# Two local transformers: q turned before the down projection, squares from the SBUF copy, the clip on ScalarE, table loads and row norm moved

## The chip, the cores and the metric

The kernel runs on all eight cores of one Trainium2 chip. Every core executes the same program on its share of the data. A core has five engines that run their own instruction streams and meet only at semaphores: TensorE (PE in the rows, its weight loads PEld), VectorE (DVE), ScalarE (ACT), GpSimd (POOL) and SyncE (SP, which issues DMAs). The metric is the device time in microseconds (us) of the slowest core, as a median of several executions.

## The reference

The whole program is a sequence of eight sublayers with a layer norm behind each. Two of them, `L0_ffn` and `L3_ffn`, are small local transformers, and only these two are touched. One layer of them computes (cut; `L0_ffn` has 2 layers, 8 heads, window 64; `L3_ffn` has 6 layers, 16 heads, window 32; the width is 128 and a head has 64 columns):

```python
qkv = shift_tokens(x) @ Wqkv
q, k, v = jnp.split(qkv, 3, -1)
q = l2norm(q) * qs                # t / max(norm(t), 1e-12)
k = l2norm(k) * ksc
q = q * cos * scale + rotate_half(q) * sin * scale
k = k * cos * inv + rotate_half(k) * sin * inv
x = local_attention(q, k, v) @ Wo + x     # softmax over a window and the one before it
h = shift_tokens(x)
h = (h - mu) / jnp.sqrt(var + 1e-05) * g + bln
a, gate = jnp.split(h @ W1 + b1, 2, -1)
x = a * gelu(gate) @ W2 + b2 + x
```

## The kernel before

Each local transformer is one phase, `local_transformer_phase`. In the names of the trace the first is `l0f_layers`, the second `l3f_layers`. The work is cut into tiles of 128 tokens: the first has 16 tile steps (2 layers of 8 tiles), the second 24 (6 layers of 4 tiles). The phase is a software pipeline over these steps. `body(n)` is written out once per engine, and in it step n does the attention of tile n, the projections and rotations of tile n + 1, and the feed-forward part of tiles n - 1 and n - 2. All order is fixed by hand: each engine has its own list of instructions, and semaphores tie the lists together.

The spine of `body(n)` is the attention: PE computes the scores of eight heads (`scores`, L1244), DVE adds the mask and finds the row minimum head by head (`lowest`, L1422), ACT takes the exponentials of four heads at a time (`exp`, L1370), PE turns them (`turn`, L1254), DVE copies the turned block to SBUF (`copy_turned`, L1431), PE multiplies with v (`product`, L1268), DVE divides by the sum (`result`, L1456 and L1458). With 16 heads a step has two `scores` and four turns and products (numbered 0 to 3 below), with 8 heads one and two.

Between these pieces stand the items of a table, `aux[g]`: for each half-chunk g of the body the PE matmuls that are filled in there (`fill`), and at the same place in ACT's and DVE's lists the copies out of PSUM (`copy_out`, `take`). The items are q, k, v (the projections, L1190; q and k copied by ACT at L1311), qT and kT (the rotated q and k turned, L1205), oT (the attention's output turned), wo (output projection, L1196), rows (the shifted rows turned, L1208), norm (the normalized rows turned back, L1211), gate and value (first feed-forward matmul, L1219), down (the second, L1223). With 16 heads q, k, v, qT, kT and oT come in two chunks of 512 columns.

The items share four PSUM banks in strict rotation: `place` gives each item the next bank, in the order of the table. An item's matmul waits until the item four places earlier in the rotation has been copied out of its bank. So the order in the table decides both when an item runs and whose copy it waits for.

Around the items stand single steps whose place is given by `at`:
- `norms` (ACT, L1354 and L1356): 1/norm of q and k as exp(-0.5 ln(ss)); `ss` are sums of squares that DVE reduces (`squares`, L1437) from `sq`, which ACT writes as Square from PSUM (L1312), one instruction per chunk. DVE's `clip` (L1441) raises `ss` to 1e-24 before that.
- `shift_rows` (ACT, L1348 and L1349): writes `fT`, which the item rows needs.
- `row_norm` (ACT, L1361 and L1363): 1/sqrt of the row variance that DVE finds from rows (`mv`, L1482).
- `row_scale` (DVE, L1465): the normalized rows `hn`. A drain behind it (L1466) releases the bank of rows.
- `q_add` (DVE, L1446): adds the two halves of the rotated q that GpSimd prepares; qT waits for it.

ACT switches its function table twice a step: to the Gelu set ahead of gate (L1324), and back to the set with ln and exp behind it (L1329).

Of the kernel before, what the change touches and what calls it, by code (L numbers as in the profile page):

```python
# [14 lines left out]
P = 128  # L15
# [904 lines left out]
def local_transformer_phase(nc, S, name, nt, depth, heads, window, wqkv, q_scale, k_scale, wo, w1, w2, vecs, rope, band):  # L920
# [29 lines left out]
    if G == 8:  # L950
        aux = [chunks_of("q"), [("norm", 0)], chunks_of("oT"), [("wo", 0)], [("gate", 0)], [("rows", 0)], [("value", 0)],
               [("down", 0)] + chunks_of("qT"), chunks_of("v", "kT", "k")]
        at = {"norms": 2, "shift_rows": 4, "row_norm": 5, "row_scale": 7, "q_add": 6}
    else:
        aux = [chunks_of("q"), [("norm", 0)], chunks_of("oT"), [("gate", 0), ("wo", 0)],
               [("value", 0)] + chunks_of("v", "qT") + [("rows", 0)] + chunks_of("kT") + [("down", 0)] + chunks_of("k")]
        at = {"norms": 2, "shift_rows": 4, "row_norm": 4, "row_scale": 4, "q_add": 4}
# [19 lines left out]
    with ExitStack() as ctx:  # L977
# [23 lines left out]
        stats, mv = sb("stats", [P, 6]), sb("mv", [P, 2])  # L1001
        log_var, rstd, eps = sb("log_var", [P, 1]), sb("rstd", [P, 1]), sb("eps", [P, 1])
        gate, u = sb("gate", [P, NH, P]), sb("u", [P, NH, P])
# [5 lines left out]
        vm_ready = [sem("vm_ready0"), sem("vm_ready1")]  # L1009
        eps_ready, sq_read, squared, norm_ready = sem("eps_ready"), sem("sq_read"), sem("squared"), sem("norm_ready")  # L1010
        q_started, k_started, q_rotated, k_rotated = (sem(n) for n in ("q_started", "k_started", "q_rotated", "k_rotated"))
# [282 lines left out]
        def _(act):  # L1294
# [3 lines left out]
            def copy_out(n, item):  # L1298
# [6 lines left out]
                if what in ("q", "k"):  # L1305
                    i, cols = "qk".index(what), slice(c * BANK, (c + 1) * BANK)
                    if c == 0 and m:

                        act.wait_ge((q_started, k_started)[i], m)
                        act.wait_ge(sq_read, 2 * m - i)  # L1310
                    act.activation(raw[i][:, cols], src, ACT.Copy)  # L1311
                    last = act.activation(sq[:, i, cols], src, ACT.Square)  # L1312
                elif what == "qT":
                    last = act.activation(qT[1 - p][:, 4 * c:4 * c + 4, :], src.rearrange("p (g n) -> p g n", g=4), ACT.Copy)
                elif what == "oT":
                    last = act.activation(oT[:, c * BANK:(c + 1) * BANK], src, ACT.Copy)
                else:
                    l, t = divmod(m, TILES)
                    if t == 0:
                        act.wait_ge(*loaded(w_ff, l, n_ff))  # L1320
                    if m:

                        act.wait_ge(*is_copied(n - 1, ("value", 0)))
                    act.preload_act_table_set("gelu_and_others")  # L1324
                    for c in range(NH):
                        last = act.activation(gate[0:chunk[c], c, :], src[0:chunk[c], c * P:(c + 1) * P], ACT.Gelu, bias=vec[l % 2][0:chunk[c], NH + c:NH + c + 1])
# [4 lines left out]
            def body(n):  # L1331
# [19 lines left out]
                def norms():  # L1351

                    act.wait_ge(squared, n + 2)
                    act.activation(logs[:], ss[:], ACT.Ln)  # L1354
                    act.drain()
# [18 lines left out]
                for g in range(G + 1):  # L1374
                    c = g // 2
                    ahead = pairs and g % 2 == 0 and c + 1 < Q
                    if ahead and c % 2 == 0:
                        exp(c + 1)
                    if out and g == at["shift_rows"]:
                        shift_rows()  # L1380
                    if g == G and present(n, "k"):
                        shift_tokens(n + 2)
                    for it in body_items(n, g):
                        copy_out(n, it)
                    if prep and g == at["norms"]:
                        norms()
                    if out and g == at["row_norm"]:
                        row_norm()
# [7 lines left out]
        def _(dve):  # L1396
            dve.memset(eps[:], EPS).then_inc(eps_ready, 1)
            dve.wait_ge(zeroed, 1)
# [8 lines left out]
            def body(n):  # L1407
# [25 lines left out]
                def squares(i, what):  # L1433
                    wait_copied(dve, n + 1 + behind[what], what)
                    if i and n >= 0:
                        dve.wait_ge(norm_ready, n + 1)
                    dve.tensor_reduce(ss[:, i, :], sq[:, i, :].rearrange("p (h d) -> p h d", h=heads), AX, ALU.add).then_inc(sq_read, 1)  # L1437

                def clip():
                    dve.drain()  # L1440
                    dve.tensor_scalar(ss[:], ss[:], 1e-24, None, ALU.max).then_inc(squared, 1)  # L1441

# [69 lines left out]
                for g in range(G):  # L1512
# [5 lines left out]
                    if pairs and g % 2 and c:  # L1518
                        result(c - 1)
                    for it in body_items(n, g):  # L1520
                        take(it)
                    if prep and g == 0:
                        squares(1, "k")
                    if prep and g == 1:
                        squares(0, "q")
                        clip()
                    if prep and g == at["q_add"]:
                        add_q()
                    if out and g == at["row_scale"]:
                        row_scale()  # L1530
                if pairs:
# [816 lines left out]
```

## Time and profile before

| | us |
|---|---|
| median of 3 executions | 2644.06 |
| lowest and highest of them | 2641.46 and 2760.42 |
| the profiled execution, its own time | 2661.05 |
| its span, core 3 (the slowest) | 2659.3 |
| its shortest core span, core 6 | 2625.4 |
| PE busy, share of the span | 2135.6, 80% |
| DVE busy | 1740.3, 65% |
| ACT busy | 1592.6, 60% |
| POOL busy | 781.8, 29% |

The profile is of core 3. The span runs from the first to the last instruction; the rows of the trace count their time from the span's start. `l0f_layers` lies from about 377 to 657 us of it, `l3f_layers` from about 2006 to 2647 us. The granted clock is given as a share of full speed: 1.00 is 2.4 GHz, 0.50 is 1.2 GHz, and a mean between the two is a mix of both.

### The profile page before, as it was taken

The numbers are of one execution on the slowest core, as the hardware profiler recorded it, in microseconds if no ns is written. First come the engines' busy times: TensorE is split into PE (matmuls) and PEld (weight loads), VectorE is DVE, ScalarE is ACT, GpSimd is POOL, SyncE is SP. The second block draws the span as 40 slices with busy tenths as digits, with TensorE's granted clock in tenths as the row PEclk, the third lists the DMA queues.
The fourth block names the chain that finished last, engine by engine and source line by source line (L and its number), as shares of the span: only waits on it lengthen the run. The fifth ranks groups of instructions, "written<-read, shape, count | busy, mean of one in ns | idle before, by whom it ended". The sixth has DMA issues, their size and how long they took to land. (4 is left out here: it accounts for less than half of the span.)

```text
span 2659.3 us, 50920 instructions; the slowest of 8 cores (2625.4 to 2659.3 us)
## 1 busy us (share of the span) xinstructions
PE 2135.6 (80%) x17680; PEld 1388.8 (52%) x17680; DVE 1740.3 (65%) x4991; ACT 1592.6 (60%) x3575; POOL 781.8 (29%) x799
## 2 busy tenths in 40 slices
PE   5999957886499747849999999969374888888886
PEld 3655545555255535625555555647252556656655
DVE  3999926765499738936666666421344777777775
ACT  3999916775388615526777777523132666756664
POOL 1000025652100010023333333000105665756751
PEclk7999969998699957879999999979666999989997
DMA  3221111000100002474444443010003111111100
GB/s 103 72 73 58 57 60 30 18 22 7 61 18 17 12 21 89 127 162 109 100 97 102 99 101 70 1 64 1 20 2 98 44 36 47 51 35 46 27 20 9
DMA packets 97880, 145.38 MB, mean 55 GB/s; under 512 B 14237, under 2 KB 65226, under 8 KB 96426
## 3 DMA queue, kind: packets, MB, share of 16 engines
q1 hardware_dynamic: 97370, 141.58, 20.4%
q8 instruction: 145, 2.38, 0.4%
q14 instruction: 109, 0.89, 0.1%
q0 software_dynamic: 256, 0.52, 0.1%
HBM read 103.78 MB, written 24.71 MB: 48 GB/s over the span
## 5 line engine op out<-in xcount | busy, mean ns | idle before, releaser
L645 PE MATMUL l2a_att_ps<-l2a_att_kT,l2a_att_qT 128*128 128x512 f32 (+3 forms) x768 | 309.9, 513 | 38.6 <-DVE l2a_att_qT L768 28.6
L787 DVE CUSTOM_DVE_ANT_0 l2a_att_s<-l2a_att_ps,mask 128x128 f32<-128x128 f32 (+7 forms) x256 | 192.5, 752 | 103.1 <-PE l2a_att_ps L649 61.9
L731 ACT ACTIVATE l2a_att_s<-l2a_att_s,l2a_att_least 128x128 f32<-128x128 f32 (+7 forms) x256 | 195.8, 765 | 36.1 <-DVE l2a_att_least L787 36.1
L645 PEld LDWEIGHTS l2a_att_ps<-l2a_att_kT,l2a_att_qT 128*128 128x128 f32 x768 | 128.0, 194 | 122.8 <-issue 107.4
L737 ACT ACTIVATE l2a_att_pT<-l2a_att_ps 128x512 f32<-128x512 f32 (+1 forms) x192 | 93.2, 487 | 139.2 <-PE l2a_att_ps L663 139.1
L589 POOL TENSOR_TENSOR l2a_att_kT<-l2a_att_k_raw,l2a_att_k_code 128x512 f32<-128x512 f32 x32 | 37.0, 1157 | 443.4 <-PE l2a_att_ps L649 267.3
L1190 PE MATMUL l3f_layers_ps<-l3f_layers_wqkv,l3f_layers_hT 128*128 128x512 f32 x288 | 154.9, 665 | 13.9 <-DMA l3f_layers_wqkv<-in_L_ffn_Wqkv 13.9
L787 DVE CUSTOM_DVE_ANT_0 l0a_att_s<-l0a_att_ps,l0a_att_bias 128x1024 f32<-128x1024 f32 x128 | 155.3, 1215 | 11.9 <-DMA l0a_att_bias<-l0a_vec 11.5
L731 ACT ACTIVATE l0a_att_s<-l0a_att_s,l0a_att_least 128x1024 f32<-128x1024 f32 x128 | 148.5, 1160 | 17.1 <-DVE l0a_att_least L787 17.0
L811 DVE SCALAR_TENSOR_TENSOR l2a_att_s<-l2a_att_s,l2a_att_factor 128x128 f32<-128x128 f32 (+7 forms) x128 | 112.4, 878 | 63.6 <-ACT l2a_att_s L743 61.6
L663 PE MATMUL l0a_att_ps<-ident,l0a_att_s 128*128 128x128 f32 x1024 | 140.8, 281 | 9.1 <-DVE l0a_att_s L808 2.6
L663 PEld LDWEIGHTS l0a_att_ps<-ident,l0a_att_s 128*128 128x128 f32 x1024 | 111.4, 142 | 69.5 <-DVE l0a_att_s L808 67.5
L737 ACT ACTIVATE l0a_att_pT<-l0a_att_ps 128x512 f32<-128x512 f32 x256 | 140.1, 603 | 9.2 <-PE l0a_att_ps L663 3.7
L1422 DVE CUSTOM_DVE_ANT_0 l3f_layers_s<-l3f_layers_ps,l3f_layers_mask,l3f_layers_rn 128x128 f32<-128x128 f32 x384 | 107.8, 344 | 47.1 <-issue 45.7
L1370 ACT ACTIVATE l3f_layers_s<-l3f_layers_s,l3f_layers_low 128x128 f32<-128x128 f32 x384 | 117.6, 388 | 25.0 <-DVE l3f_layers_low L1422 24.9
L731 ACT ACTIVATE l1a_att_s<-l1a_att_s,l1a_att_least 128x128 f32<-128x128 f32 (+7 forms) x128 | 99.4, 776 | 26.0 <-DVE l1a_att_least L787 25.1
L743 ACT ACTIVATE l2a_att_s<-l2a_att_s,l2a_att_factor 128x128 f32<-128x128 f32 (+7 forms) x128 | 98.5, 769 | 18.8 <-DVE l2a_att_factor L798 16.8
L663 PE MATMUL l2a_att_ps<-ident,l2a_att_s 128*128 128x128 f32 x576 | 105.6, 294 | 5.1 <-DVE l2a_att_s L811 5.1
L808 DVE TENSOR_SCALAR l0a_att_s<-l0a_att_s,l0a_att_factor 128x1024 f32<-128x1024 f32 x128 | 96.4, 753 | 12.6 <-issue 0.4
L787 DVE CUSTOM_DVE_ANT_0 l1a_att_s<-l1a_att_ps,mask 128x128 f32<-128x128 f32 (+7 forms) x128 | 95.7, 748 | 9.7 <-PE l1a_att_ps L645 9.6
L663 PE MATMUL l1a_att_ps<-ident,l1a_att_s 128*128 128x128 f32 x576 | 89.8, 284 | 14.0 <-DVE l1a_att_s L808 11.7
L737 ACT ACTIVATE l1a_att_pT<-l1a_att_ps 128x128 f32<-128x128 f32 (+2 forms) x192 | 87.3, 489 | 22.6 <-PE l1a_att_ps L663 22.5
(532 smaller groups left out, 5712.1 us busy)
## 6 DMA issues: line engine op xcount, KB each, us to landing
l2a_att_q_raw<-l2a_q SPq DMA_DIRECT2D x32, 512.0 KB
l0a_att_bias<-l0a_vec SPq DMA_DIRECT2D x16, 960.0 KB
l3f_layers_wqkv<-in_L_ffn_Wqkv SPq DMA_DIRECT2D x6, 1536.0 KB, 8.9
l2a_q<-l2a_route_q_stage SPq DMA_DIRECT2D x8, 1024.0 KB, 5.3
l2a_k<-l2a_route_k_stage SPq DMA_DIRECT2D x8, 1024.0 KB, 5.3
l2a_att_k_raw<-l2a_k SPq DMA_DIRECT2D x16, 512.0 KB
l2a_att_k_raw<-l2a_k SPq DMA_DIRECT2D x32, 256.0 KB
l2a_att_k_code<-l2a_code SPq DMA_DIRECT2D x32, 256.0 KB
```

Source lines behind the costliest of these rows:

```text
L589: pool.tensor_tensor(kT[b][:, at], k_raw[:, 0, at], k_code[:, 0, at], ALU.mult)
L645: mm = pe.matmul(banks[:, j // BANK, 0:m], qT[b][:, at:at + P], kT[b][:, j:j + m], start=True, stop=(slots == 1))
L663: mm = pe.transpose(turn_bank(use)[:, j * P:(j + 1) * P], s[:, n % BUFS, 0, kt * P:(kt + 1) * P], S.ident[:])
L731: act.activation(x, x, ACT.Exp, bias=least[:, n % BUFS, slot:slot + 1], scale=-1.0, accum_out=total[:, n % BUFS, slot:slot + 1]).then_inc( ...
L737: act.activation(into, source, ACT.Copy).then_inc(pT_ready[i], 1)
L743: act.activation(x, x, ACT.Copy, scale=factor[:, n % BUFS, 0:1]).then_inc(scaled, 1)
L787: dve.tensor_tensor_reduce(s[:, n % BUFS, slot, 0:n_keys], source, add, 1.0, 3.0e38, ALU.add, ALU.min, least[:, n % BUFS, slot:slot + 1]). ...
L808: dve.tensor_scalar(p[0], p[0], factor[:, at, 0:1], None, ALU.mult).then_inc(combined, 1)
L811: dve.scalar_tensor_tensor(out=p[0], in0=p[1], scalar=factor[:, at, 1:2], in1=p[0], op0=ALU.mult, op1=ALU.add).then_inc(combined, 1)
L1190: mm = pe.matmul(out, hT[m % 2][:], wqkv_sb[l % 2][:, col:col + BANK], start=True, stop=True)
L1370: act.activation(p, p, ACT.Exp, bias=low[:, x // 2 % 2, 4 * (x % 2) + j:4 * (x % 2) + j + 1], scale=-1.0).then_inc(p_ready, 1)
L1422: dve.tensor_tensor_reduce(s[:, x % 2, j, :], ps[:, 2 + j % 2, j // 2 * P:(j // 2 + 1) * P], mask[:, min(n % TILES, 1), :], rn[p][:, 0, h: ...
```

## The change

Five edits, all in `local_transformer_phase`:
1. With 16 heads only, the table: norm comes first and q second, and the two chunks of qT come ahead of down. `q_add` moves from g = 6 to g = 5. Since the banks go round in the table's order, each item's predecessor in its bank changes too: oT's second chunk now waits for norm's copy where it waited for q's, qT's second chunk for gate's where it waited for rows', and down for rows'.
2. Square reads the SBUF copy `raw` in one instruction over all chunks, behind a wait for the copies of all chunks; the banks of q and k are released by the copy alone.
3. `clip` on DVE and its drain go. ACT does max(ss - 1e-24, 0) as a Relu and adds 1e-24 back as the bias of the Ln, with a drain between the two.
4. The Gelu table is loaded at the head of its g, ahead of `shift_rows`, where it stood inside `copy_out` behind the wait for gate.
5. `row_scale` on DVE stands ahead of the items of its g where g is below G; with 8 heads, where `row_norm` stands in the last g, it comes ahead of the copy of k on ACT.

```diff
     if G == 8:
-        aux = [chunks_of("q"), [("norm", 0)], chunks_of("oT"), [("wo", 0)], [("gate", 0)], [("rows", 0)], [("value", 0)],
-               [("down", 0)] + chunks_of("qT"), chunks_of("v", "kT", "k")]
-        at = {"norms": 2, "shift_rows": 4, "row_norm": 5, "row_scale": 7, "q_add": 6}
+        aux = [[("norm", 0)], chunks_of("q"), chunks_of("oT"), [("wo", 0)], [("gate", 0)], [("rows", 0)], [("value", 0)],
+               chunks_of("qT") + [("down", 0)], chunks_of("v", "kT", "k")]
+        at = {"norms": 2, "shift_rows": 4, "row_norm": 5, "row_scale": 7, "q_add": 5}
...
-                    act.activation(raw[i][:, cols], src, ACT.Copy)
-                    last = act.activation(sq[:, i, cols], src, ACT.Square)
+                    act.activation(raw[i][:, cols], src, ACT.Copy).then_inc(copied[place[n, item][0]], 1)
+                    if c == NC - 1:
+                        for k, before in sorted(place[n, (what, c)] for c in range(NC)):
+                            act.wait_ge(copied[k], before + 1)
+                        act.activation(sq[:, i, :], raw[i][:], ACT.Square).then_inc(sq_ready[i], 1)
+                    return
...
-                    act.preload_act_table_set("gelu_and_others")
...
-                    act.wait_ge(squared, n + 2)
-                    act.activation(logs[:], ss[:], ACT.Ln)
+                    act.wait_ge(sq_read, 2 * n + 4)
+                    act.activation(logs[:], ss[:], ACT.Relu, bias=clip[:, 0:1])
+                    act.drain()
+                    act.activation(logs[:], logs[:], ACT.Ln, bias=clip[:, 1:2])
...
+                    if present(n, "gate") and ("gate", 0) in aux[g]:
+                        act.preload_act_table_set("gelu_and_others")
                     if out and g == at["shift_rows"]:
                         shift_rows()
...
-                    for it in body_items(n, g):
-                        copy_out(n, it)
+                    if out and g == at["row_norm"] == G:
+                        for it in body_items(n, g):
+                            if it == ("k", 0):
+                                row_norm()
+                            copy_out(n, it)
+                        if not present(n, "k"):
+                            row_norm()
+                    else:
+                        for it in body_items(n, g):
+                            copy_out(n, it)
...
                 def squares(i, what):
-                    wait_copied(dve, n + 1 + behind[what], what)
+                    dve.wait_ge(sq_ready[i], n + 2)
...
-                def clip():
-                    dve.drain()
-                    dve.tensor_scalar(ss[:], ss[:], 1e-24, None, ALU.max).then_inc(squared, 1)
...
+                    if out and g == at["row_scale"]:
+                        row_scale()
                     for it in body_items(n, g):
                         take(it)
...
-                        clip()
                     if prep and g == at["q_add"]:
                         add_q()
-                    if out and g == at["row_scale"]:
-                        row_scale()
```

On PE, at the head of a step of the second transformer (16 heads), there stands before, from the scores (L1244) to the second turn (L1254 behind L1205):

```order
L1244 MATMUL l3f_layers_ps<-l3f_layers_kT,l3f_layers_qT 64x128 x16
L1190 MATMUL l3f_layers_ps<-l3f_layers_wqkv,l3f_layers_hT 128x512 x2
L1254 MATMUL l3f_layers_ps<-ident,l3f_layers_s 128x128 x4
L1211 MATMUL l3f_layers_ps<-ident,l3f_layers_hn 128x128
L1205 MATMUL l3f_layers_ps<-ident,l3f_layers_o 128x128 x8
L1254 MATMUL l3f_layers_ps<-ident,l3f_layers_s 128x128 x4
```

and after:

```order
L1245 MATMUL l3f_layers_ps<-l3f_layers_kT,l3f_layers_qT 64x128 x16
L1212 MATMUL l3f_layers_ps<-ident,l3f_layers_hn 128x128
L1255 MATMUL l3f_layers_ps<-ident,l3f_layers_s 128x128 x4
L1191 MATMUL l3f_layers_ps<-l3f_layers_wqkv,l3f_layers_hT 128x512 x2
L1206 MATMUL l3f_layers_ps<-ident,l3f_layers_o 128x128 x8
L1255 MATMUL l3f_layers_ps<-ident,l3f_layers_s 128x128 x4
```

The two chunks of q have moved from ahead of the first turn to behind it, and norm stands in their place.

On ACT, in the middle of the same step, from the norms (`logs`, `rn`) to the row norm (`log_var`), before:

```order
L1354 ACTIVATE l3f_layers_logs<-l3f_layers_ss 128x32
L1356 ACTIVATE l3f_layers_rn<-l3f_layers_logs 128x32
L1370 ACTIVATE l3f_layers_s<-l3f_layers_s,l3f_layers_low 128x128 x8
L1348 ACTIVATE l3f_layers_fT<-l3f_layers_xm 64x128
L1349 ACTIVATE l3f_layers_fT<-l3f_layers_xm 64x128
L1324 ACT_TABLE_LOAD
L1326 ACTIVATE l3f_layers_gate<-l3f_layers_ps,l3f_layers_vec 128x128 x2
```

and after:

```order
L1358 ACTIVATE l3f_layers_logs<-l3f_layers_ss,l3f_layers_clip 128x32
L1360 ACTIVATE l3f_layers_logs<-l3f_layers_logs,l3f_layers_clip 128x32
L1362 ACTIVATE l3f_layers_rn<-l3f_layers_logs 128x32
L1376 ACTIVATE l3f_layers_s<-l3f_layers_s,l3f_layers_low 128x128 x8
L1386 ACT_TABLE_LOAD
L1352 ACTIVATE l3f_layers_fT<-l3f_layers_xm 64x128
L1353 ACTIVATE l3f_layers_fT<-l3f_layers_xm 64x128
L1330 ACTIVATE l3f_layers_gate<-l3f_layers_ps,l3f_layers_vec 128x128 x2
```

One activation (the Relu) has come in ahead of the eight exponentials, and the table load has moved from behind `fT` to ahead of it.

On ACT at the end of a step of the first transformer (8 heads), from the copy of qT to the next step's exponentials, before:

```order
L1314 ACTIVATE l0f_layers_qT<-l0f_layers_ps 128x512
L1311 ACTIVATE l0f_layers_k_raw<-l0f_layers_ps 128x512
L1312 ACTIVATE l0f_layers_sq<-l0f_layers_ps 128x512
L1361 ACTIVATE l0f_layers_log_var<-l0f_layers_mv,l0f_layers_eps 128x1
L1363 ACTIVATE l0f_layers_rstd<-l0f_layers_log_var 128x1
L1370 ACTIVATE l0f_layers_s<-l0f_layers_s,l0f_layers_low 128x128 x8
```

and after:

```order
L1319 ACTIVATE l0f_layers_qT<-l0f_layers_ps 128x512
L1367 ACTIVATE l0f_layers_log_var<-l0f_layers_mv,l0f_layers_eps 128x1
L1369 ACTIVATE l0f_layers_rstd<-l0f_layers_log_var 128x1
L1312 ACTIVATE l0f_layers_k_raw<-l0f_layers_ps 128x512
L1316 ACTIVATE l0f_layers_sq<-l0f_layers_k_raw 128x512
L1376 ACTIVATE l0f_layers_s<-l0f_layers_s,l0f_layers_low 128x128 x8
```

The two activations of the row norm have moved ahead of the copy of k.

## Rows read from the trace of the kernel before

**Rows 1.** `l3f_layers` by step: stretch, length, busy PE PEld DVE ACT POOL, PEclk, DMA

```profile
2154.10:2177.90 23.80, 20.18 (x218) 14.37 (x217) 18.46 (x62) 16.54 (x42) 15.06 (x16) 1.00 0.08 18
...
2225.00:2250.50 25.50, 21.74 (x219) 15.46 (x218) 18.61 (x62) 16.60 (x42) 15.62 (x17) 0.93 0.14 37
...
2321.50:2353.50 32.00, 24.25 (x215) 16.71 (x214) 23.11 (x61) 16.92 (x43) 17.26 (x17) 0.83 0.12 30
...
2426.90:2453.80 26.90, 23.13 (x219) 15.97 (x218) 18.69 (x61) 16.56 (x42) 15.57 (x17) 0.87 0.13 35
...
sum 541.70, PE 458.31 PEld 327.26 DVE 405.78 ACT 357.53 POOL 337.19; mean PE 20.83 PEld 14.88 DVE 18.44 ACT 16.25 POOL 15.33
```

**Rows 2.** The same by step of `l0f_layers`

```profile
488.60:503.40 14.80, 11.48 (x120) 8.23 (x119) 10.64 (x37) 11.14 (x28) 11.80 (x14) 1.00 0.09 20
503.40:519.30 15.90, 12.99 (x120) 9.38 (x120) 11.22 (x37) 11.31 (x28) 7.52 (x8) 0.89 0.08 18
...
sum 183.70, PE 146.79 PEld 105.47 DVE 129.70 ACT 134.05 POOL 102.96; mean PE 12.23 PEld 8.79 DVE 10.81 ACT 11.17 POOL 8.58
```

**Rows 3.** Timeline, `l0f_layers`, PE: start, us, instruction, idle before and releaser

```profile
492.47 1.12 PE L1190 MATMUL l0f_layers_ps<-l0f_layers_wqkv,l0f_layers_hT 128*128 128x512 f32 x2 [1.22 <-DVEq L1466]
494.48 0.66 PE L1254 MATMUL l0f_layers_ps<-ident,l0f_layers_s 128*128 128x128 f32 x4 [0.88 <-ACT l0f_layers_s L1370]
...
502.74 0.30 PE L1208 MATMUL l0f_layers_ps<-ident,l0f_layers_fT 128*128 128x128 f32 x1 [0.63 <-ACT l0f_layers_fT L1349]
```

**Rows 4.** The same step, DVE

```profile
491.96 0.41 DVE L1465 TENSOR_SCALAR l0f_layers_hn<-l0f_layers_ps,l0f_layers_mv,l0f_layers_rstd 128x128 f32<-128x128 f32 x1 [2.24 <-ACT l0f_layers_rstd L1363]
```

**Rows 5.** The same step, ACT

```profile
488.44 0.60 ACT L1314 ACTIVATE l0f_layers_qT<-l0f_layers_ps 128x512 f32<-128x512 f32 x1
...
491.36 0.29 ACT L1361 ACTIVATE l0f_layers_log_var<-l0f_layers_mv,l0f_layers_eps 128x1 f32<-128x1 f32 x1
```

**Rows 6.** Timeline of one step of `l3f_layers`, PE

```profile
2165.41 1.98 PE L1190 MATMUL l3f_layers_ps<-l3f_layers_wqkv,l3f_layers_hT 128*128 128x512 f32 x4
2167.41 0.66 PE L1254 MATMUL l3f_layers_ps<-ident,l3f_layers_s 128*128 128x128 f32 x4
...
2177.05 0.30 PE L1208 MATMUL l3f_layers_ps<-ident,l3f_layers_fT 128*128 128x128 f32 x1 [0.17 <-ACT l3f_layers_fT L1349]
```

**Rows 7.** PE near the end of the step before that one

```profile
2156.41 0.91 PE L1223 MATMUL l3f_layers_ps<-l3f_layers_u,l3f_layers_w 128*128 128x128 f32 x6 [1.16 <-DVE l3f_layers_u L1494]
...
2158.67 0.66 PE L1205 MATMUL l3f_layers_ps<-ident,l3f_layers_q_rot 128*128 128x128 f32 x4 [0.50 <-DVEq L1466]
```

**Rows 8.** The step of Rows 6, DVE

```profile
2170.55 1.22 DVE L1437 TENSOR_REDUCE l3f_layers_ss<-l3f_layers_sq 128x16 f32<-128x1024 f32 x1 [0.30 <-ACT l3f_layers_sq L1312]
2171.87 0.82 DVE L1441 TENSOR_SCALAR l3f_layers_ss<-l3f_layers_ss 128x32 f32<-128x32 f32 x1
...
2177.88 0.18 DVE L1482 BATCH_NORM_AGGREGATE l3f_layers_mv<-l3f_layers_stats 128x2 f32<-128x6 f32 x1
2178.49 0.69 DVE L1431 COPY l3f_layers_pT<-l3f_layers_ps 128x512 f32<-128x512 f32 x1 [0.43 <-PE l3f_layers_ps L1254]
...
2181.87 0.34 DVE L1498 SCALAR_TENSOR_TENSOR xT<-l3f_layers_ps,l3f_layers_vec,l3f_layers_xm 128x128 f32<-128x128 f32 x1
2182.13 0.40 DVE L1465 TENSOR_SCALAR l3f_layers_hn<-l3f_layers_ps,l3f_layers_mv,l3f_layers_rstd 128x128 f32<-128x128 f32 x1
```

**Rows 9.** The step of Rows 6, ACT

```profile
2169.86 0.59 ACT L1312 ACTIVATE l3f_layers_sq<-l3f_layers_ps 128x512 f32<-128x512 f32 x1
...
2173.58 2.45 ACT L1370 ACTIVATE l3f_layers_s<-l3f_layers_s,l3f_layers_low 128x128 f32<-128x128 f32 x8 [0.34 <-DVE l3f_layers_low L1422]
...
2176.93 1.28 ACT L1324 ACT_TABLE_LOAD   x1
2178.22 0.87 ACT L1326 ACTIVATE l3f_layers_gate<-l3f_layers_ps,l3f_layers_vec 128x128 f32<-128x128 f32 x3
```

**Rows 10.** Groups by shape, ACT: another stage's activation from SBUF to SBUF

```profile
L1749 ACT ACTIVATE l2a_route_sin<-l2a_route_angle 128x1024 f32<-128x1024 f32 x8 | 8.5, 1065 | 0.0
```

More of the change, by code:

```diff
@@ L1001, in local_transformer_phase @@
         stats, mv = sb("stats", [P, 6]), sb("mv", [P, 2])
-        log_var, rstd, eps = sb("log_var", [P, 1]), sb("rstd", [P, 1]), sb("eps", [P, 1])
+        log_var, rstd, eps, clip = sb("log_var", [P, 1]), sb("rstd", [P, 1]), sb("eps", [P, 1]), sb("clip", [P, 2])
         gate, u = sb("gate", [P, NH, P]), sb("u", [P, NH, P])
@@ L1009, in local_transformer_phase @@
         vm_ready = [sem("vm_ready0"), sem("vm_ready1")]
-        eps_ready, sq_read, squared, norm_ready = sem("eps_ready"), sem("sq_read"), sem("squared"), sem("norm_ready")
+        sq_ready = [sem("q_sq_ready"), sem("k_sq_ready")]
+        eps_ready, sq_read, norm_ready = sem("eps_ready"), sem("sq_read"), sem("norm_ready")
         q_started, k_started, q_rotated, k_rotated = (sem(n) for n in ("q_started", "k_started", "q_rotated", "k_rotated"))
@@ L1382, in body @@
                         shift_tokens(n + 2)
-                    for it in body_items(n, g):
-                        copy_out(n, it)
+                    if out and g == at["row_norm"] == G:
[8 more added lines that the diff above has]
+                            copy_out(n, it)
                     if prep and g == at["norms"]:
                         norms()
-                    if out and g == at["row_norm"]:
+                    if out and g == at["row_norm"] < G:
                         row_norm()
@@ L1396, in _ @@
         def _(dve):
-            dve.memset(eps[:], EPS).then_inc(eps_ready, 1)
+            dve.memset(clip[:, 0:1], -1e-24)
+            dve.memset(clip[:, 1:2], 1e-24)
+            dve.memset(eps[:], EPS)
+            dve.drain().then_inc(eps_ready, 1)
             dve.wait_ge(zeroed, 1)
```

## The prediction

> **What bounds the kernel now.** I read the busy time by step first, one stretch from one row statistic (`mv`) to the next, and then the timeline of one quiet step in each transformer, engine by engine. Only 16 steps of `l0f_layers` and 24 of `l3f_layers` can change. A step of `l3f_layers` takes 23.8 us when the clock is granted in full, and 21 of the 22 steps between the first and the last statistic take (541.7 - 32.0)/21 = 24.3 us in the mean; the one of 32.0 us I leave as it is [rows 1]. A step of `l0f_layers` takes 14.8 us at the full clock and 183.7/12 = 15.3 us in the mean [rows 2]. The reader is to see that PE is busy for 20.2 of 23.8 us and 11.5 of 14.8 us, no engine more: PE has the most work, but each step closes as a ring in which PE, DVE and ACT hand over to one another. So I follow the ring, not the busiest engine.
>
> The ring of `l0f_layers`: behind the scores, q's matmul waits 1.22 us for the drain L1466, since q's bank is the one that rows used [rows 3]. That drain stands behind `hn`, which itself waited 2.24 us on DVE for ACT's `rstd` [rows 4]. ACT was free at 488.44 + 0.60 = 489.04, but the row norm stood behind both instructions on k and began at 491.36 [rows 5]. DVE's row minima, and with them exponentials, first turn, norms, table loads, `fT` and the item rows, all follow `hn` on DVE. PE waits for the exponentials (0.88) and for `fT` (0.63) in the same step [rows 3]: they move with the head of the ring.
>
> The ring of `l3f_layers`: the scores end, PE fills the wait for the exponentials with q's two chunks (1.98 us) and turns the first block at 2167.41 [rows 6]. From the squares of q on, DVE is the late one: sum, clip, turned block, row minima, the statistics, gate times value, `q_add`, `hn` [rows 8], while PE waits for it at down (1.16) and at qT's second chunk (0.50, for the drain again) [rows 7].
>
> **The change, part by part.**
>
> *`l0f_layers`, the row norm ahead of k.* ACT can begin it at 489.04 instead of 491.36; with 0.60 from there to `hn` (491.36 to 491.96), `rstd` is ready at 489.64. DVE was free from 491.96 - 2.24 = 489.72, so `hn` and its drain are over by about 490.2, before PE asks for the bank at 492.47 - 1.22 = 491.25. The wait goes whole, 1.22 us, and the row minima that followed `hn` move by the same. What is late next is the wait for the exponentials, which keeps its length. The other edits here roughly cancel: Square can no longer overlap its copy and reads SBUF (later by some 0.2 to 0.3), DVE's clip and drain go, ACT gets the Relu and its drain in their stead. I take 0 for these, with 0.3 us either way. The Gelu load starts right behind the norms in both kernels. So -1.25 us a step, and 15 steps have both a step before and one behind: -19 us.
>
> *`l3f_layers`, q behind the first turn.* PE has only norm (one transpose) between the scores and the turn, so it idles from about 2165.7 to 2167.4, 1.7 us in one piece. The turn takes 0.66, so q begins at about 2168.0 and with its 1.98 us ends at 2169.95 instead of 2167.39 [rows 6]. ACT, free of exponentials by then, copies the second chunk (0.58) and waits for that copy to land (0.1); then the one Square. No row has a Square of 1024 columns from SBUF: two of the present form have 2 x 0.59 = 1.18 [rows 9], another function with the same shape and memories has 1.065 [rows 10], the nearest row, which I take. It ends at 2169.95 + 0.05 + 0.58 + 0.1 + 1.07 = 2171.75 instead of 2169.86 + 0.59 = 2170.45. DVE's sum of q's squares begins 1.3 later, at 2171.85 instead of 2170.55. The clip gives back 2172.69 - 2171.77 = 0.92 (sum's end to clip's end) [rows 8]. Net +0.35 for the row minima behind it. The Relu and its drain fall into the 0.34 us that ACT waited for those minima [rows 9]; k's Square, which ends the step's copies on ACT, can delay the first exponentials by at most 0.1.
>
> *The table load ahead of `fT`.* The eight exponentials end at 2173.58 + 2.45 = 2176.03, now 2176.4. Then comes the load, 1.28 us [rows 9], then `fT`. Before, `fT` was over when the load began, 2176.93, 0.90 behind the exponentials; part of that was a wait for `xm`, which the load now covers, and I take 0.65 without it: `fT` ends at 2178.3 instead of 2176.9. PE stands at the item rows for it (it waited 0.17 there already [rows 6]); value, the last turn and the last but one product are queued behind. Rows runs at 2178.4 instead of 2177.05. Gate itself comes out much as before, since it has the load behind it already. `mv` began 2177.88 - 2177.35 = 0.53 behind the end of rows [rows 6, 8]; I take 0.1 of that as DVE's own lateness, so `mv` moves by 1.25, to 2179.1.
>
> *DVE's tail.* Before, `hn` began 2182.13 - 2177.88 = 4.25 behind `mv`; in that stood 0.43 of waiting for the turn and 0.26 of `xT` (2181.87 to 2182.13) [rows 8]. After, `q_add`, turned block, gate times value, result and `hn` run without either: 3.56. So `hn` begins at 2179.13 + 3.56 = 2182.7 instead of 2182.13, +0.56. Before, its drain released qT's second chunk (0.66), now it releases down (0.91) [rows 7], which then stands ahead of the last product, v, kT and k: +0.25. The two waits at down and qT that the new order removes were PE's, not the ring's. Together +0.8 us a step, 23 steps: +18.4 us. This sum is most sensitive to DVE's tail: from 0 (if the tail is quicker by half a microsecond and the Square shorter) to +1.2.
>
> *The clock.* In `l0f_layers` a step with a granted clock of 0.89 takes 15.9 us beside 14.8 at 1.00 [rows 2]; in `l3f_layers` 25.5 at 0.93 and 26.9 at 0.87 beside 23.8 [rows 1]. 0.5 us a step goes there in the mean, in both. In `l0f_layers` PE idles 1.22 and then 0.88 us at the head of a step [rows 3], and by the means (15.3 - 14.8)/(15.9 - 14.8), about every second step, has a fall. The change takes the first of the two away there and puts 1.7 us in one piece at the head of each step of `l3f_layers`, besides longer waits at rows and down. I let half of the 0.5 come back in `l0f_layers` (15 x 0.27 = -4) and let `l3f_layers` fall in every second step at 1.7 each (25.5 - 23.8), 0.85 in place of 0.5: 23 x 0.35 = +8. Ends: -8 and 0 for the first, 0 and +30 for the second (every step, then about 1.3 more than now).
>
> **Sum:** -19 - 4 + 18.4 + 8 = +3 us. Against the profiled execution's 2661.05 (span 2659.3, 1.8 around it) that is 2664; against the median of 2644.06, 17 lower because core 3 was that execution's straggler, 2647 us.
>
> The Trainium skill (ScalarE: Activation LUTs, What ACT_TABLE_LOAD costs) gives 1283 ns for the load and 1380 ns for a drain with it. The row agrees with the load, and gate starts at its end (2176.93 + 1.28, 2178.22) [rows 9]: no drain is to be seen. By the page's sum the load ahead of `fT` would cost 1.38 us a step more, an estimate, and the total would be 23 x 1.38 = 32 us higher.
>
> **The rivals.** (A) *The order does what it is for: faster.* If DVE's tail does not bind, the waits at down and qT (1.16 + 0.50 [rows 7]) come off and the later start of rows is hidden under PE's own work: -1 us a step, -23, with -23 from the first transformer: 2598 us. For it: these are PE's longest waits. Against it: both end on DVE, and nothing but the clip shortens DVE's list.
>
> (B) *The clock in `l3f_layers`: slower.* The 1.7 us of idle time at the head brings the half clock in nearly every step, on q and the scores, which the ring now waits for. At 1.7 us a step instead of 0.5 that is +28 instead of +8; with falls twice a step, as in the row of 26.9 us [rows 1], +3.1 - 0.5 = 2.6 a step or +60. The middle, +48 in all, gives 2692 us. It makes the kernel slower once falls cost more than about 0.7 us a step. For it: the idle time is longer in one piece than any that the quiet step shows. Against it: in `l0f_layers` a like total brings falls in only every second step. The Trainium skill says that "the default state is throttled, and activity releases the throttle" (TensorE: Matmul & The Clock Gate, Part 1); that speaks for this rival and does not size it.
>
> (C) *The gain in `l0f_layers` doesn't come* (the change doesn't do what it says): the row norm waits for `mv` and holds up k's copy and Square, so `hn` comes no earlier. For it: `mv` comes late in the step. Against it: DVE had `mv` and was idle from 489.72 on [rows 4]. Then -4 at best is left: 2644 + 18 + 8 - 2 = 2668 us.
>
> (D) *ACT stands still behind the load as long again as the load takes*, so `fT` comes another 1.28 us later: 23 x 1.28 = 29, 2676 us. Against it: gate starts where the load ends [rows 9]. This is the page's drain as a mechanism.
>
> **How the numbers follow.** Forecast 0.62, A 0.12, B 0.13, C 0.10, D 0.03. The forecast's own terms reach from -27 (first) and 0 (second) to -15 and +48: 2617 to 2677. The range goes on to B's 2692 and, at the low end, part of the way to A: 2612 to 2690 leaves out most of A, half of B and little else. 2% of 2644 is 53 us, about what a measurement of this kernel can tell from no change. Faster by that (below 2591) is the better half of A: 0.06. Slower (above 2697) is the worse half of B: 0.07. Within: 0.87.
>
> **What would show it.** In the profile after: q's matmul in `l0f_layers` behind the scores with no wait for the drain, steps of 13.5 us; in `l3f_layers` a PE wait of about 1.7 us for exponentials ahead of the first turn, ACT's load ahead of `fT` and a PE wait of over 1 us at rows, a wait of about 1.3 at down for DVE's drain, none at qT's second chunk or oT's, steps of 24.6 us at the full clock; DVE's small in-place clip gone. The prediction is wrong if steps of `l3f_layers` come out at 23.8 or less at the full clock (DVE's tail was mis-sized), or above 26 (the clock), or if those of `l0f_layers` stay at 14.8.

## The result, and the profile after

The median of five executions is 2623.90 us, against 2644.06 before. The ratio is 0.9912 with a 95% interval of [0.9893, 0.993]: the kernel became 0.9% faster, some 20 us, where +3 us had been forecast. Executions in which the cores of one die were granted less clock than the others are left out of every ratio here, though not of the medians, and of the second experiment too few were left for a ratio.

The profiled execution took 2623.9 us; its slowest core is core 2, with a span of 2622.0. By step, `l3f_layers` on that core (the columns of [rows 1]):

```profile
2246.90:2271.30 24.40, 19.50 (x218) 14.46 (x217) 17.75 (x60) 17.24 (x41) 18.86 (x22) 1.00 0.15 39
2271.30:2295.90 24.60, 21.13 (x219) 15.91 (x218) 17.92 (x61) 17.37 (x41) 15.19 (x16) 0.93 0.26 85
2295.90:2322.00 26.10, 21.20 (x218) 15.32 (x217) 17.73 (x61) 17.27 (x41) 15.32 (x16) 0.93 0.14 37
...
2444.50:2472.70 28.20, 22.62 (x217) 16.27 (x216) 18.20 (x61) 17.27 (x41) 19.16 (x22) 0.88 0.13 34
...
sum 499.30, PE 407.98 PEld 301.46 DVE 355.25 ACT 345.69 POOL 316.30; mean PE 20.40 PEld 15.07 DVE 17.76 ACT 17.28 POOL 15.81
```

The sum is over 20 steps. Against [rows 1] a quiet step, that is one with a granted clock of 1.00, is longer: 24.40 instead of 23.80. And two steps with the same granted clock of 0.93 now differ: one takes 0.2 us more than a quiet one, the other 1.7. A fall, as a drop of the granted clock from 1.00 to 0.50 is called here, does not cost the same wherever it stands.

The same for `l0f_layers`:

```profile
491.10:504.60 13.50, 11.54 (x121) 8.14 (x120) 10.98 (x37) 11.84 (x29) 7.55 (x8) 1.00 0.10 22
...
sum 162.50, PE 138.64 PEld 97.67 DVE 132.19 ACT 142.28 POOL 100.70; mean PE 11.55 PEld 8.14 DVE 11.02 ACT 11.86 POOL 8.39
```

13.5 us instead of 14.8 [rows 2], and all twelve steps at a clock of 1.00. On PE, with DVE's `hn` and ACT's list, in that step:

```profile
493.64 1.12 PE L1191 MATMUL l0f_layers_ps<-l0f_layers_wqkv,l0f_layers_hT 128*128 128x512 f32 x2
495.64 0.66 PE L1255 MATMUL l0f_layers_ps<-ident,l0f_layers_s 128*128 128x128 f32 x4 [0.87 <-ACT l0f_layers_s L1376]
```
```profile
492.12 0.40 DVE L1480 TENSOR_SCALAR l0f_layers_hn<-l0f_layers_ps,l0f_layers_mv,l0f_layers_rstd 128x128 f32<-128x128 f32 x1
```
```profile
490.89 0.60 ACT L1319 ACTIVATE l0f_layers_qT<-l0f_layers_ps 128x512 f32<-128x512 f32 x1
491.51 0.29 ACT L1367 ACTIVATE l0f_layers_log_var<-l0f_layers_mv,l0f_layers_eps 128x1 f32<-128x1 f32 x1
```

The row norm stands right behind qT's copy, `hn` no longer waits, and q's matmul has lost its 1.22 us [rows 3 to 5]. The wait of 0.87 for the exponentials is as long as it was.

One quiet step of `l3f_layers`, PE, from qT and down at the end of the step before to rows:

```profile
2248.46 1.07 PE L1206 MATMUL l3f_layers_ps<-ident,l3f_layers_q_rot 128*128 128x128 f32 x8 [0.25 <-DVE l3f_layers_q_rot L1461]
2250.70 0.94 PE L1224 MATMUL l3f_layers_ps<-l3f_layers_u,l3f_layers_w 128*128 128x128 f32 x6 [1.17 <-DVEq L1481]
...
2257.72 0.33 PE L1212 MATMUL l3f_layers_ps<-ident,l3f_layers_hn 128*128 128x128 f32 x1
2259.76 0.66 PE L1255 MATMUL l3f_layers_ps<-ident,l3f_layers_s 128*128 128x128 f32 x4 [1.72 <-ACT l3f_layers_s L1376]
2260.25 1.88 PE L1191 MATMUL l3f_layers_ps<-l3f_layers_wqkv,l3f_layers_hT 128*128 128x512 f32 x4
...
2270.64 0.30 PE L1209 MATMUL l3f_layers_ps<-ident,l3f_layers_fT 128*128 128x128 f32 x1 [1.27 <-ACT l3f_layers_fT L1353]
2270.77 1.10 PE L1220 MATMUL l3f_layers_ps<-l3f_layers_hnT,l3f_layers_w 128*128 128x128 f32 x6
```

DVE: the row statistic of the step before to its `hn`, then the sum of q's squares and the next statistic:

```profile
2246.91 0.18 DVE L1497 BATCH_NORM_AGGREGATE l3f_layers_mv<-l3f_layers_stats 128x2 f32<-128x6 f32 x1
2247.01 1.31 DVE L1461 TENSOR_TENSOR l3f_layers_q_rot<-l3f_layers_q_rot,l3f_layers_q_tmp 128x1024 f32<-128x1024 f32 x1
...
2250.19 0.40 DVE L1480 TENSOR_SCALAR l3f_layers_hn<-l3f_layers_ps,l3f_layers_mv,l3f_layers_rstd 128x128 f32<-128x128 f32 x1
...
2263.95 1.22 DVE L1456 TENSOR_REDUCE l3f_layers_ss<-l3f_layers_sq 128x16 f32<-128x1024 f32 x1 [1.36 <-ACT l3f_layers_sq L1316]
...
2271.35 0.18 DVE L1497 BATCH_NORM_AGGREGATE l3f_layers_mv<-l3f_layers_stats 128x2 f32<-128x6 f32 x1
```

ACT, with the one Square of q, the Relu (L1358) and the load ahead of `fT`:

```profile
2262.86 1.06 ACT L1316 ACTIVATE l3f_layers_sq<-l3f_layers_q_raw 128x1024 f32<-128x1024 f32 x1
...
2265.21 0.32 ACT L1358 ACTIVATE l3f_layers_logs<-l3f_layers_ss,l3f_layers_clip 128x32 f32<-128x32 f32 x1 [0.32 <-DVE l3f_layers_ss L1456]
...
2266.12 2.43 ACT L1376 ACTIVATE l3f_layers_s<-l3f_layers_s,l3f_layers_low 128x128 f32<-128x128 f32 x8
2268.57 1.28 ACT L1386 ACT_TABLE_LOAD   x1
2269.86 0.31 ACT L1352 ACTIVATE l3f_layers_fT<-l3f_layers_xm 64x128 f32<-64x128 f32 x1
```

Every wait stands where it was forecast: 1.72 ahead of the first turn, 1.27 at rows, 1.17 at down for DVE's drain, none at qT's second chunk. Square takes 1.06, and `fT` begins 0.01 behind the load's end.

Where the 20 us come from, as a mean over the eight cores. "Undisturbed" takes for each step the shortest of the eight cores, "falls" is what the cores need beyond that, which is the granted clock's part:

| us | before | after | measured | forecast |
|---|---|---|---|---|
| `l0f_layers`, a quiet step | 14.83 | 13.52 | -1.31 | -1.25 |
| `l0f_layers`, undisturbed, 15 steps | 215.6 | 195.4 | -20.2 | -19 |
| `l0f_layers`, falls | 5.7 | 1.7 | -4.0 | -4 |
| `l3f_layers`, a quiet step | 23.80 | 24.32 | +0.52 | +0.8 |
| `l3f_layers`, undisturbed, 23 steps | 527.1 | 540.5 | +13.4 | +18.4 |
| `l3f_layers`, falls | 13.8 | 9.0 | -4.8 | +8 |

With what stands ahead of the first of these steps and behind the last, the first phase is 26.1 us shorter and the second 5.6 us longer (280.0 to 253.9 and 627.1 to 632.7): -20.5 together, as in the medians. The forecast missed by 23: 13 of it are the falls in the second transformer, 5 its steps, and the rest the phases' ends and the first transformer's small misses. The -4.8 is not all the order's doing: in experiment 1 the second transformer is that of the kernel before, and falls cost 8.9 us there, as much as in the kernel after. Against that execution the order changed nothing here, where +8 had been forecast.

### The profile page after: what moved, and what is told of

It reads as the page before. It is cut to its first block and busy times, and to the rows that moved or that the text cites. A ratio compares the mean times of both kernels' runs of the same rounds, so it can differ in the third digit from the quotient of the medians.

```text
span 2622.0 us, 50808 instructions; the slowest of 8 cores (2606.8 to 2622.0 us)
## 1 busy us (share of the span) xinstructions
PE 2092.3 (80%) x17587; PEld 1379.6 (53%) x17680; DVE 1720.4 (66%) x4955; ACT 1620.4 (62%) x3567; POOL 779.4 (30%) x799
## 5 line engine op out<-in xcount | busy, mean ns | idle before, releaser
L645 PE MATMUL l2a_att_ps<-l2a_att_kT,l2a_att_qT 128*128 128x512 f32 (+3 forms) x768 | 308.9, 512 | 37.0 <-DVE l2a_att_qT L768 26.9
L731 ACT ACTIVATE l1a_att_s<-l1a_att_s,l1a_att_least 128x128 f32<-128x128 f32 (+7 forms) x128 | 99.3, 776 | 24.7 <-DVE l1a_att_least L787 23.8
```

What stands on the lines that cost most here:

```text
L645: mm = pe.matmul(banks[:, j // BANK, 0:m], qT[b][:, at:at + P], kT[b][:, j:j + m], start=True, stop=(slots == 1))
L731: act.activation(x, x, ACT.Exp, bias=least[:, n % BUFS, slot:slot + 1], scale=-1.0, accum_out=total[:, n % BUFS, slot:slot + 1]).then_inc( ...
```

## The experiments

The theory behind them: in the first transformer the row norm alone matters; in the second two delays (q behind the first turn, the load ahead of `fT`) lengthen the step and the rest of the change shortens it. The rivals: the order as a whole brings the time, or the clock does. "Kernel 2" below is the kernel of experiment 2, and so on.

**1. The row norm alone,** put into the kernel before:

```diff
+                    if out and g == at["row_norm"] == G:
+                        for it in body_items(n, g):
+                            if it == ("k", 0):
+                                row_norm()
+                            copy_out(n, it)
...
```

> The kernel before with one edit alone: with 8 heads the row norm stands ahead of the copy of k on ACT. Theory (the row norm held the bank that q needs, and nothing else in the first transformer matters): its undisturbed step goes from 14.8 to 13.6 us, the wait of q's matmul for the drain is gone, its falls of the clock go with it, and the whole is 24 to 27 us faster than before, with the second transformer as it was (23.7 us a step). Rival (squares, clip and Relu carry a good part of the gain there): the step stays above 14.2 us and the whole gains under 15 us.

Measured: 2627.52 us, ratio 0.988 [0.9798, 0.9962]. Steps of 13.53 us in the first transformer, falls of 2.4 instead of 5.7; 23.80 in the second, as before. In a quiet step the first transformer's whole gain is this one edit. Over its 15 steps, falls included, it brings 21.3 of 24.2 us. The two phases together are 22.1 us shorter than before, against 20.5 with the whole change: the other four edits together brought nothing.

**2. The load back behind `fT`,** in the kernel after:

```diff
+                    act.preload_act_table_set("gelu_and_others")
                     for c in range(NH):
...
-                    if present(n, "gate") and ("gate", 0) in aux[g]:
-                        act.preload_act_table_set("gelu_and_others")
```

> The changed kernel with the Gelu table load back behind fT. Theory (the load ahead of fT delays rows, and with it the statistics and DVE's tail): the undisturbed step of the second transformer goes from 24.4 to 23.4 or 23.5 us, PE's wait at rows falls from 1.3 to 0.3 us or less, 20 to 23 us faster than the changed kernel. Rival (DVE is late there anyway, or gate now comes late in its stead): 24.2 us or more a step, under 5 us.

A miss. Rows came early again (0.17 us of waiting), but the step stayed at 24.30. Falls went up to 26.9 us. DVE, GpSimd and PE of one step:

```profile
2388.74 2.23 DVE L1460 TENSOR_TENSOR l3f_layers_q_rot<-l3f_layers_q_rot,l3f_layers_q_tmp 128x1024 f32<-128x1024 f32 x1
```
```profile
2387.99 1.90 POOL L1170 TENSOR_TENSOR l3f_layers_k_rot<-l3f_layers_k_rot,l3f_layers_rn 128x1024 f32<-128x1024 f32 x1
```
```profile
2391.12 1.06 PE L1206 MATMUL l3f_layers_ps<-ident,l3f_layers_q_rot 128*128 128x128 f32 x8 [1.29 <-DVE l3f_layers_q_rot L1460]
2393.36 1.65 PE L1224 MATMUL l3f_layers_ps<-l3f_layers_u,l3f_layers_w 128*128 128x128 f32 x6 [1.17 <-DVEq L1480]
```

`q_add` takes 2.23 instead of some 1.2 us. It begins 1.15 ahead of the end of GpSimd's multiplication of k (2389.89) and ends 1.08 behind it. PE now waits 1.29 for `q_add` instead of at rows. The 80 falls behind this wait and down's are counted under 8.

**3. q back ahead of the first turn,** in the kernel after:

```diff
-        aux = [[("norm", 0)], chunks_of("q"), chunks_of("oT"), ...
+        aux = [chunks_of("q"), [("norm", 0)], chunks_of("oT"), ...
```

> The changed kernel with q back ahead of the first turn and norm behind it; qT stays ahead of down. Theory (the idle time at the head delays q, Square and the sum): PE's wait of 1.7 us at the first turn is gone, the undisturbed step goes from 24.4 to 23.5 us, some 20 us faster than the changed kernel. On the clock: if the idle time at the head makes the falls, the 9 us that they cost in the mean of the cores fall to 4 or less; if not, they stay near 9.

A miss of the same kind: 2638.86 us, ratio 0.9926 [0.9872, 0.998], steps of 24.27. `q_add` takes 2.07 and ends again 1.08 behind the multiplication. What it asked of the falls is answered by 8.

**4. Both,** the edits of 2 and 3 in one kernel, so that of the new order in `l3f_layers` qT ahead of down, the earlier `q_add` and the earlier `row_scale` are left:

> The changed kernel with both: q ahead of the first turn, and the load behind fT. Theory (the two delays lie on the same ring, one behind the other): both savings add up, the undisturbed step of the second transformer is 22.4 to 22.8 us, 40 to 46 us faster than the changed kernel and 2.2 to 2.6% faster than the kernel before. Rival (PE or the round of banks binds next): 23.3 us or more a step, no better than the better of the two single edits.

As expected: 2580.86 us, ratio 0.972 [0.965, 0.9791], steps of 22.40, falls of 2.5. Both engines, one step:

```profile
2118.36 1.19 DVE L1460 TENSOR_TENSOR l3f_layers_q_rot<-l3f_layers_q_rot,l3f_layers_q_tmp 128x1024 f32<-128x1024 f32 x1
```
```profile
2118.45 2.86 POOL L1170 TENSOR_TENSOR l3f_layers_k_rot<-l3f_layers_k_rot,l3f_layers_rn 128x1024 f32<-128x1024 f32 x1
```

Here `q_add` is the first by 0.09 us, and it is the multiplication that takes 2.86 instead of 1.90. Taking one delay away gives nothing, and both give 1.9 us a step. The explanation, which 5 and 6 test: GpSimd's list sets the end of `q_add` as long as the multiplication begins first, since the two do not run side by side (the exclusion, below). That list runs without a gap of note from k's first piece to the multiplication, 14.8 us, in the quiet step of the kernel after (first and last instructions):

```profile
2257.00 1.27 POOL L1055 TENSOR_TENSOR l3f_layers_k_rot<-l3f_layers_k_raw,l3f_layers_rope_l 128x512 f32<-128x512 f32 x1
...
2269.90 1.90 POOL L1170 TENSOR_TENSOR l3f_layers_k_rot<-l3f_layers_k_rot,l3f_layers_rn 128x1024 f32<-128x1024 f32 x1
```

**5 and 6. The multiplication made to wait for `q_add`,** in kernels 2 and 3, to see each delay without the exclusion:

```diff
                 pool.wait_ge(norm_ready, n + 2)
+                if G == 8:
+                    pool.wait_ge(q_rotated, n + 2)
```

> The load back behind fT, as in the run before, and GpSimd's multiplication of k (1.9 us) waits for DVE's q_add. Theory P (that multiplication and q_add keep each other out, and q_add, 2.3 us long in the run before, stood behind it): q_add takes 1.2 us and ends near 15.0 us behind the scores instead of 16.0, the undisturbed step of the second transformer goes from 24.3 to 23.3 us. Theory R (the ring through DVE's statistics, with q_add long for another reason): q_add stays over 2 us and the step at 24.3.

> The same wait of GpSimd's multiplication for q_add, here with q ahead of the first turn and the load ahead of fT. Theory P: q_add from 2.05 to 1.2 us, the undisturbed step from 24.3 to 23.4 us. Theory R: no change, 24.3.

One step of kernel 5:

```profile
2121.95 1.19 DVE L1462 TENSOR_TENSOR l3f_layers_q_rot<-l3f_layers_q_rot,l3f_layers_q_tmp 128x1024 f32<-128x1024 f32 x1
```
```profile
2123.28 1.90 POOL L1172 TENSOR_TENSOR l3f_layers_k_rot<-l3f_layers_k_rot,l3f_layers_rn 128x1024 f32<-128x1024 f32 x1 [2.25 <-DVE l3f_layers_q_rot L1462]
```

Both as expected: 2604.09 us, ratio 0.9836 [0.9765, 0.9907] and steps of 23.33; 2600.97 us, 0.9788 [0.9734, 0.9842] and 23.39. `q_add` takes 1.19 in both. A wait added on GpSimd made the step 0.9 to 1.0 us shorter than in 2 and 3. Now the delays add up: 22.40 + (23.33 - 22.40) + (23.39 - 22.40) = 24.32, the step of the kernel after. q behind the turn costs 0.93 a step, the load ahead of `fT` 0.99.

**7. Squares and clip alone** (edits 2 and 3), in the kernel before:

```diff
-                    last = act.activation(sq[:, i, cols], src, ACT.Square)
+                        act.activation(sq[:, i, :], raw[i][:], ACT.Square).then_inc(sq_ready[i], 1)
...
-                        clip()
```

> The kernel before with two edits alone: one Square from the SBUF copy, and the clip as Relu and bias on ACT, in both transformers. Theory: in the first the row norm still holds q's bank, its step stays at 14.8 (within 0.2) and its length within 4 us; in the second DVE is 0.5 to 0.7 us earlier and q_add meets the end of GpSimd's multiplication, 23.3 to 23.5 us a step instead of 23.8. Rival (the work only moves from DVE to ACT, and Square's wait takes it back): both steps unchanged within 0.15 us.

The first transformer is as expected (14.86). In the second a step takes 23.06, 0.74 less than before: more than expected. The time shows little of it, a ratio of 0.9981 [0.9934, 1.0029]; falls are 16.7 us instead of 13.8, 82 of them instead of 51 (table under 8). With 4 this splits the 0.52, if the pieces are taken in this sequence of kernels: -0.74 for squares and clip, 22.40 - 23.06 = -0.66 for the rest of the order, +0.93 and +0.99 for the two delays.

**8. PE kept busy through the wait ahead of the first turn.** Fourteen transposes of `ident` into a bank that is free then, whose results nobody reads:

```diff
-                    pe.wait_ge(p_ready, 4 * (x + 1))
...
+                    if G == 8 and c == 0:
+                        for j in range(14):
+                            pe.transpose(ps[:, 4, j % 4 * P:(j % 4 + 1) * P], S.ident[:], S.ident[:])
+                    pe.wait_ge(p_ready, 4 * (x + 1))
```

> The changed kernel with 14 extra transposes on PE, of a constant into the bank that the first turn then overwrites, in the idle time ahead of that turn in the second transformer (extra work that no result uses). The undisturbed step stays at 24.3 us, as the work ends before the exponentials are there. If that idle time makes the falls of the clock, the 9.0 us that falls cost there in the mean of the cores go to 4 or less; if the waits at rows and down make them, they stay at 7 or more.

```profile
2129.42 1.69 PE L1255 MATMUL l3f_layers_ps<-ident 128*128 128x128 f32 x14
2131.29 0.66 PE L1258 MATMUL l3f_layers_ps<-ident,l3f_layers_s 128*128 128x128 f32 x4 [0.18 <-ACT l3f_layers_s L1379]
```

As expected: steps of 24.43, falls of 3.3 us instead of 9.0 (2626.09 us, ratio to the kernel before 0.9897 [0.9839, 0.9955]). The idle time at the head costs some 6 us in all, not the 0.85 x 23 = 20 of the forecast; between the medians of two such kernels that is too little to tell, and it is read from the falls alone. Counting in the records of the eight cores where the granted clock went from 1.00 to 0.50 in these 184 steps, and what PE had just waited for:

| falls | all | at the head (first turn, or the scores ahead of it) | at down and qT | at rows |
|---|---|---|---|---|
| before | 51 | 7 | 41 | 0 |
| 1 | 44 | 8 | 35 | 0 |
| after | 72 | 26 | 3 | 43 |
| 2 | 104 | 24 | 80 | 0 |
| 4 | 13 | 5 | 8 | 0 |
| 5 | 38 | 38 | 0 | 0 |
| 7 | 82 | 5 | 77 | 0 |
| 8 | 32 | 0 | 10 | 22 |

Three falls of the kernel before and one of kernel 1 stand behind no such wait. The falls at the head in before, 1, 4 and 7 all lie in the last step but one, where q is not projected any more and PE waits 1.92 us; in the kernel after, 2 and 5 they are spread over the steps.

What one costs is read from the two steps with a clock of 0.93 in the kernel after. That of 2295.90, with its fall at the first turn, takes 1.7 us more than a quiet one; that of 2271.30, with its fall at rows (the value matmul of 2270.77 takes 1.10 there), takes 0.2. The value matmul and the turn are slow then, but down waits for DVE behind them anyway. So the 26 at the head cost 26 x 1.7 / 8 = 5.5 us a core, about what 8 took away (9.0 - 3.3 = 5.7), and the 43 at rows about 1. In kernel 5, whose falls all stand at the head, the same price gives 38 x 1.7 / 8 = 8.1 us, and 8.0 were measured. Of the kernel before, one of the falls at qT's second chunk:

```profile
2229.78 1.12 PE L1205 MATMUL l3f_layers_ps<-ident,l3f_layers_q_rot 128*128 128x128 f32 x4 [0.49 <-DVEq L1466]
2231.89 2.59 PE L1190 MATMUL l3f_layers_ps<-l3f_layers_wqkv,l3f_layers_hT 128*128 128x512 f32 x4
```

This is in the step of 2225.00, 1.7 us longer than a quiet one [rows 1]: v's matmuls take 2.59 instead of the 1.98 that as many of q's take [rows 6], with nothing behind them in the step to hide it. Kernel 7, with the order of before, keeps these falls, and the kernel after and 4 lose nearly all of them. Kernel 2 puts 1.29 us of waiting at qT beside the 1.17 at down, and they are back. So the dear falls go with the pair of waits at down and qT. That the pair is what brings them is not shown apart from the rest of the order.

**9. Both delays out, and the multiplication behind `q_add`:** 4 with the wait of 5.

> The fourth kernel with the wait of the fifth: q's projection ahead of the first turn, the Gelu load behind fT, and GpSimd's multiplication of k's rotation begins only when DVE's q_add is through. In the fourth kernel q_add began 0.06 us ahead of the multiplication, took 1.19, and the multiplication 2.90 instead of 1.90: the two did not run side by side, and k's rotation ended 1.19 + 1.90 = 3.1 behind q_add's start either way. So the theory of the exclusion expects nothing but safety: steps of 22.4 us in the second transformer, q_add 1.2, the multiplication 1.9 long and beginning where q_add ends, 13.5 in the first transformer, 0.970 to 0.976 of the kernel before. Rival: the two do overlap in part, and a wait by semaphore only delays k's rotation by what they shared: steps of 22.6 to 23.0 and 0.976 to 0.985.

```profile
2115.54 1.19 DVE L1462 TENSOR_TENSOR l3f_layers_q_rot<-l3f_layers_q_rot,l3f_layers_q_tmp 128x1024 f32<-128x1024 f32 x1
```
```profile
2116.88 1.90 POOL L1172 TENSOR_TENSOR l3f_layers_k_rot<-l3f_layers_k_rot,l3f_layers_rn 128x1024 f32<-128x1024 f32 x1 [1.40 <-DVE l3f_layers_q_rot L1462]
```

As the theory expected: 2574.39 us, ratio 0.9709 [0.9676, 0.9743], steps of 22.40, 1.19 and 1.90 one behind the other, 0.9 us of falls. It is the fastest of the kernels here, and does not hang on 0.09 us. In the first transformer the load ahead of `fT` had been worth keeping: the last two of its 15 steps take 19.6 us with it (after, 8) and 21.7 without (2, 5, 9).

**10. `q_add` on GpSimd,** in 4:

```diff
+                if G == 8:
+                    pool.wait_ge(q_started, n + 2)
+                    pool.tensor_tensor(by_head(rot[0]), by_head(rot[0]), by_head(tmp[0]), ALU.add).then_inc(q_rotated, 1)
...
```

With 16 heads DVE's list has no `q_add` then.

> The fourth kernel with q_add done by GpSimd, ahead of its addition for k, in place of DVE. It asks what closes the ring once q_add is off DVE. By the theory (GpSimd's list and DVE's q_add are one queue): GpSimd's list grows by an addition, which the trace has at some 1.2 to 1.9 us, and DVE's tail loses 1.2, but hn then waits for ACT's rstd, so steps come out at 22.2 to 22.5, no more than 0.2 below the fourth kernel, 0.968 to 0.976 of the kernel before. Rival: DVE's tail alone binds, and its 1.2 us come off whole: 21.2 to 21.5, 0.96 or less. Other rival: GpSimd's longer list makes k late for the next scores: over 22.8, 0.98 or more.

As the theory expected: 2580.28 us, ratio 0.9733 [0.9703, 0.9763], steps of 22.37. The addition takes 2.36 us on GpSimd, more than the 1.2 to 1.9 that had been expected. DVE's tail is 1.2 us lighter and the step 0.03 shorter, so with both delays out DVE's list alone does not close the ring. That `hn` waits for ACT's `rstd` in its place was expected, but these runs do not separate it from GpSimd's longer list or another cause.

## Why the prediction was wrong

**The failed step is the clock in `l3f_layers`:** "let `l3f_layers` fall in every second step at 1.7 each (25.5 - 23.8), 0.85 in place of 0.5: 23 x 0.35 = +8". It measured -4.8 from one profiled execution to the other, and nothing against the falls of 1. The price of a fall at the head was right (1.7), the number was not: 26 in 184 steps instead of every second one. The larger error is in what the new falls were set against. Before, 41 of 51 falls stood behind the waits at down and qT (35 of 44 in 1); with the new order 3 are left there. The prediction followed these waits only as PE's time, found that they were not the ring's, and priced their removal at nothing. The 43 new falls at rows were foreseen by their cause ("longer waits at rows"), but they stand where a later wait absorbs them.

**The sum of the ring in `l3f_layers`** had the right sign and the wrong size, +0.8 for +0.52. `mv` moved by 1.16 us against the scores (2177.88 - 2165.41 = 12.47 before, 2271.35 - 2257.72 = 13.63 after) for 1.25 forecast, and the rest from `hn` to the end of the next scores grew by 0.45 for 0.25 (2257.72 - 2250.19 = 7.53, for 23.80 - (2182.13 - 2165.41) = 7.08). DVE's tail was mis-sized: from 4.25 to 3.56 us between `mv` and `hn` in the forecast, to 2250.19 - 2246.91 = 3.28 in the trace. It had been named as what the sum hangs on. What the prediction didn't see at all is that this tail leans on GpSimd, whose list it never followed, though POOL is busy 15.06 of the 23.80 us of such a step [rows 1]. In the kernel after this shows in `q_add` alone, 1.31 to 1.44 us in the step above where 1.19 is its own time; it decides what taking out a delay brings (2 and 3).

**The first transformer** came out as argued: -20.2 for -19, -4.0 for -4, and 1 shows that nearly all of it is the row norm. **Square, the Relu, the load** cost what the nearest rows gave: 1.06 for 1.065, and `fT` starts at the load's end. So rival D is out. The Trainium skill (ScalarE: Activation LUTs, What ACT_TABLE_LOAD costs) has a drain of some 1380 ns with every switch of the table; the trace does not agree, as `fT` begins 0.01 us behind the load's end. **Rival C** is out by 1, **rival B** by the count of the falls under 8. B's sum had a slip: 28 and 60 have 44 as their middle, which makes +39 in all and 2683 us, not +48 and 2692. **Rival A** was half right: the order does have a gain, 0.66 us a step and most of the dear falls, but only once its two delays are out (4 and 9).

What stays open is why a given wait brings a fall in some steps and not in others: in the kernel after PE waits about 1.7 us at the head in every quiet step, and the clock falls there in 26 of 184. Nor is it shown what closes the ring at 22.40 us, with both delays and the exclusion out of the way.

## What to carry to other kernels

A reordering that costs and gains should be priced piece by piece, for each wait that it removes as well as for each that it adds: the same change without two of its moves was worth 2.8% instead of 0.9%. Where PE's clock falls, ask what runs during the slow stretch: behind it a wait for another engine gives the time back, and without one it is lost whole. And when an instruction takes longer than its own time, look at what the other engines are doing at that moment before changing the order around it.

## What the runs showed of the hardware

DVE's addition of two SBUF tensors and GpSimd's multiplication of two SBUF tensors, both 128x1024 in f32, did not run side by side. The one that began second took its own time and about what was left of the other: 1.19 became 2.23 and 2.07 (2, 3), 1.90 became 2.86 (4). With a semaphore between them each kept its own time (5, 6, 9). The Trainium skill (SBUF — State Buffer, SBUF: two separate sides) says that DVE and GpSimd share a port pair under "an exclusive lock, not a bandwidth split", held for the whole instruction, by a DVE instruction with two SBUF inputs too when GpSimd's reads SBUF. The trace agrees: in 2 and 3 `q_add` ended 1.08 behind the multiplication, nearly its 1.19 alone, whatever its own start.
